# Reordering one static plan: the maxima's combining as its own item, hand-overs steps apart, an earlier first group

## The edit

- `combine` (the minimum over the two halves of the negated maxima) leaves the item `maxima` and becomes an item of its own, right behind the last score unit of its group; `maxima` stays one unit later.
- The opening goes through two chunks before the first load, of one group, and the first score unit; loads 1 to 3, the splitting of the weights and the other six chunks are spread between the 44 score units ahead of the first exp. In the kernel before, four chunks came first, with the loads of four groups behind the second.
- The first 512 rows of x have a DMA and a semaphore of their own. For the first four chunks VectorE applies the layer norm instead of GpSimd.
- In layer A the limbs alternate between two buffers, the second being the rotary product buffers that are idle then. A store is 3 DMAs instead of 6, with the same bytes.
- For projection B, the router's preparation and the head mixing, the steps of a chunk are placed a stated number of units apart, and the rotation, the high limb, the low limb and the store of projection B are items of their own. Projection B now takes 9 units and not 6, so two chunks (and not one) are left for the start of attention B.

```diff
+def staged(at, *stages):
+
+    out = {}
+    for later, item in stages:
+        out.setdefault(at + later, []).append(item)
+    return out
+
+
+def projected_a(c):
+    return [("stats", 0, c), ("apply", 0, c), ("turn", 0, c), ("qk", 0, c, 0),
+            ("v", 0, c), ("store", 0, c)]
+
+
+def projected_b(c, at, pace):
+
+    stages = (("stats", 2, c), ("apply", 2, c), None, ("turn", 2, c), ("qk", 2, c, 0), ("qk", 2, c, 1),
+              ("rotate", 2, c), ("v", 2, c), ("high", 2, c), ("low", 2, c), ("store", 2, c))
+    return staged(at, *((int(k * pace), item) for k, item in enumerate(stages) if item))
+
+
+def prepared(layer, c, at, pace):
+
+    stages = (("stats", layer, c), ("apply", layer, c), None, None, ("turn", layer, c), None, ("logits", layer, c))
+    return staged(at, *((int(k * pace), item) for k, item in enumerate(stages) if item))
+
+
+def mixed_heads(c, at):
+    return staged(at, (0, ("oturn", c)), (3, ("omix", c)))
...
     items = [("scores", unit)]
     if unit % UNITS == 1 and unit % STEPS > 1:
         items.append(("maxima", unit // UNITS - 1))
-    if unit % STEPS == STEPS - 1:
-        items.append(("maxima", unit // UNITS))
+    if unit % UNITS == UNITS - 1:
+        items.append(("combine", unit // UNITS))
     return items
 
...
-    for c in range(4):
-        plan += normed(0, c) + projected(0, c)
-        if c == 1:
-            plan += [("load", n) for n in range(SLOTS)] + [("wsplit",)]
-    rest = [item for c in range(4, CHUNKS) for item in normed(0, c) + projected(0, c)]
-    side = spread(rest, 0, A_LEAD - 4)
+    for c in range(2):
+        plan += projected_a(c)
+    plan += [("load", 0)]
+    rest = [("load", 1)]
+    for c in range(2, CHUNKS):
+        rest += projected_a(c)
+        rest += {2: [("load", 2)], 3: [("load", 3), ("wsplit",)]}.get(c, [])
+    side = spread(rest, 1, A_LEAD - 4)
     for unit in range(A_LEAD):
         plan += scores_of(unit) + side.get(unit, [])
 
-    side = {}
+    side = {60: [("bweights",)]}
     for b in range(2):
         for h in range(HALVES):
-            add_side(side, spread(prepared(1, b * HALVES + h), (b + 1) * NG * UNITS + SUMS_AT + 4 + 8 * h,
-                                  (b + 1) * NG * UNITS + SUMS_AT + 12 + 8 * h))
-    add_side(side, {STEPS - 30: [("chain", 1, 0)], STEPS - 20: [("chain", 1, 1)], 60: [("bweights",)]})
+            add_side(side, prepared(1, b * HALVES + h, (b + 1) * NG * UNITS + SUMS_AT + 5 + 4 * h, 2))
+    add_side(side, {STEPS - 30: [("chain", 1, 0)], STEPS - 20: [("chain", 1, 1)]})
     plan += attention(0, A_LEAD, 1.0, side)
...
-        add_side(side, {at + 11: [("chain", 1, b)]})
+            add_side(side, prepared(1, b * HALVES + h, at + 1 + 4 * h, 0.7))
...
-        work = normed(2, c) + projected(2, c)
         at = (c + 1) * NE + 1
-        if at + 6 < LAYER_UNITS:
-            add_side(side, spread(work, at, at + 6))
+        if at + 9 < LAYER_UNITS:
+            add_side(side, projected_b(c, at, 0.8))
         else:
-            late += work
+            late.append(c)
         if c == 1:
-            add_side(side, {at + 7: [("load", GROUPS + n) for n in range(SLOTS)]})
+            add_side(side, {at + 9: [("load", GROUPS + n) for n in range(SLOTS)]})
...
+    for i, c in enumerate(late):
+        add_side(side, projected_b(c, 4 + 20 * i, 2))
...
+def limb_slot(m, layer, c):
+
+    if layer == 0 and c % 2:
+        return tuple(buf[:, :].bitcast(F32R) for buf in (m.prod_c, m.prod_s))
+    return m.limbs[:, 0, :], m.limbs[:, 1, :]
...
+def early(layer, c):
+    return layer == 0 and c < 4
...
-        for limb, done in ((0, s.high), (1, s.low)):
-            sp.wait_ge(done, n + 1)
-            for i, order in enumerate(((0, 0, 1), (0, 1, 0))):
-                for row in range(PRODUCTS):
-                    if order[row] == limb:
-                        sp.dma_start(m.qk_rows[b, i, row, :, h * CHUNK:(h + 1) * CHUNK].bitcast(F32),
-                                     m.limbs[:, limb, i * CHUNK:(i + 1) * CHUNK].bitcast(F32)).then_inc(s.stored, DMA)
+        rows = m.qk_rows[b].rearrange("c r p s -> (c r) p s")[:, :, h * CHUNK:(h + 1) * CHUNK].bitcast(F32)
+        high, low = (limb.bitcast(F32).rearrange("p (c s) -> p c s", c=2) for limb in limb_slot(m, layer, c))
+        sp.wait_ge(s.high, n + 1)
+        for r in (slice(0, 4, 3), slice(1, 6, 4)):
+            sp.dma_start(rows[r].rearrange("k p s -> p k s"), high).then_inc(s.stored[h], DMA)
+        sp.wait_ge(s.low, n + 1)
+        sp.dma_start(rows[2:5:2].rearrange("k p s -> p k s"), low).then_inc(s.stored[h], DMA)
 
     def load(n):
         layer, b, g = group_of(n)
-        sp.wait_ge(s.stored, DMA * 2 * PRODUCTS * (counts.nth("store", layer * 2, b * HALVES + 1) + 1))
+        for h in range(HALVES):
+            sp.wait_ge(s.stored[h], DMA * STORES * (counts.nth("store", layer * 2, b * HALVES + h) // HALVES + 1))
...
-    def high_limb(layer, c, use):
+    def high_limb(layer, c):
         n = counts.nth("store", layer, c)
-        if n:
-            act.wait_ge(s.stored, DMA * 2 * PRODUCTS * n)
+        held = n - 2 if layer == 0 else n - 1
+        if held >= 0:
+            act.wait_ge(s.stored[held % HALVES], DMA * STORES * (held // HALVES + 1))
         if layer == 0:
-            count = counts.use("qk", layer, c, use)
+            count = counts.use("qk", layer, c, 0)
             act.wait_ge(s.filled[TWO], count + 1)
             source = m.two[count % 2]
         else:
             act.wait_ge(s.rotated, c + 1)
             source = m.prod_c[:, :]
-        act.activation(m.limbs[:, 0, :], source, ACT.Copy).then_inc(s.high, 1)
+        act.activation(limb_slot(m, layer, c)[0], source, ACT.Copy).then_inc(s.high, 1)
...
+    def apply(layer, c):
+        i = counts.nth("apply", layer, c)
+        dve.wait_ge(s.rstd_done, counts.nth("stats", layer, c) + 1)
+        if i >= 2:
+            turned = [item for item in counts.turns if item[0] == "turn"][i - 2]
+            dve.wait_ge(s.filled[ONE], counts.use(*turned) + 1)
+        for t in range(CT):
+            tile = c * CT + t
+            last = dve.tensor_scalar(m.xn[:, i % 2, t * P:(t + 1) * P], m.x[:, tile_cols(tile)],
+                                     m.mean[:, tile:tile + 1], m.rstd[:, tile:tile + 1], ALU.subtract, ALU.mult)
+        last.then_inc(s.xn_done, 1)
...
+        elif kind == "combine":
+            combine(*of)
         elif kind == "maxima":
-            combine(*of)
```

More of the change, by code:

```diff
@@ L58 @@
 LOADS = 2 * GH
+STORES = 3
 ONE, TWO = "one bank", "two banks"
@@ L148, in attention @@
         at.setdefault(step, []).append(unit)
+    add_side(side, {max(at) + 1: [("maxima", base + GROUPS - 1)]})
     items = []
@@ L221, in make_plan @@
         for h in range(HALVES):
-            add_side(side, spread(prepared(1, b * HALVES + h), at + 1 + 4 * h, at + 5 + 4 * h))
-        add_side(side, {at + 11: [("chain", 1, b)]})
+            add_side(side, prepared(1, b * HALVES + h, at + 1 + 4 * h, 0.7))
+        add_side(side, {at + 12: [("chain", 1, b)]})
     late = []
     for c in range(CHUNKS):
-        work = normed(2, c) + projected(2, c)
         at = (c + 1) * NE + 1
-        if at + 6 < LAYER_UNITS:
-            add_side(side, spread(work, at, at + 6))
+        if at + 9 < LAYER_UNITS:
+            add_side(side, projected_b(c, at, 0.8))
         else:
-            late += work
+            late.append(c)
         if c == 1:
-            add_side(side, {at + 7: [("load", GROUPS + n) for n in range(SLOTS)]})
+            add_side(side, {at + 9: [("load", GROUPS + n) for n in range(SLOTS)]})
     begin = 2 * NE + 14
@@ L238, in make_plan @@
     plan += feed_forward(1, side)
-    side = spread(late, 2, 42)
+    side = {}
+    for i, c in enumerate(late):
+        add_side(side, projected_b(c, 4 + 20 * i, 2))
     for b in range(B - 1):
[L242 to L247, removed]
+        begin = (b + 1) * NG * UNITS + SUMS_AT + 4
+        for h in range(HALVES):
+            add_side(side, mixed_heads(b * HALVES + h, begin + 2 * h))
+            if b < 2:
+                add_side(side, prepared(3, b * HALVES + h, begin + 10 + 4 * h, 2))
     add_side(side, {STEPS - 30: [("chain", 3, 0)], STEPS - 20: [("chain", 3, 1)]})
@@ L251, in make_plan @@
     side = {}
-    add_side(side, spread([item for h in range(HALVES) for item in (("oturn", 6 + h), ("omix", 6 + h))], 2, 8))
+    for h in range(HALVES):
+        add_side(side, mixed_heads(6 + h, 2 + h))
     for b in range(2, B):
@@ L255, in make_plan @@
         for h in range(HALVES):
-            add_side(side, spread(prepared(3, b * HALVES + h), at + 1 + 4 * h, at + 5 + 4 * h))
-        add_side(side, {at + 11: [("chain", 3, b)]})
+            add_side(side, prepared(3, b * HALVES + h, at + 1 + 4 * h, 0.7))
+        add_side(side, {at + 12: [("chain", 3, b)]})
     plan += feed_forward(3, side)
@@ L375, in sem @@
         return ctx.enter_context(nc.semaphore(name))
+    s.x_first = [sem(f"x_first{h}") for h in range(HALVES)]
```

(38 more changed lines are left out.)

## The computation

```python
x = x + attn_a(layernorm(x), Wq, Wk, Wv)          # causal: exp(s)/sum over ALL keys, then masked
x = x + ffn(layernorm(x), ...)                    # 8 experts, top 2 by softmax + bias, one shared, SwiGLU
x = x + attn_b(layernorm(x), w_qkv, w_out, b_out) # rotary q and k, full softmax, output projection
x = x + ffn(layernorm(x), ...)                    # the same weights
```

## Baseline

| what | before |
|---|---|
| median time (3 runs) | 2564.66 us |
| lowest, highest run | 2555.61, 2615.72 us |
| profiled execution, its own time | 2579.61 us |
| its span | 2577.6 us |
| mean granted TensorE clock | 0.712 |
| TensorE busy | 2289.0 us (89%) |
| VectorE busy | 1475.0 us (57%) |
| ScalarE busy | 1453.3 us (56%) |
| GpSimd busy | 614.6 us (24%) |
| chain that ended last: TensorE, VectorE, GpSimd | 74%, 13%, 5% |

### One profiled run, no edit

The page is one execution under the profiler, slowest core; times in us unless marked ns, Lnnn a source line. Parts: engine busy times, 40 slices in busy tenths (PEclk is TensorE's granted clock), DMA queues, the critical chain, the costliest instruction groups (busy, mean ns, idle before and its releaser), DMA issues.

```text
span 2577.6 us, 42007 instructions
## 1 busy us (share of the span) xinstructions
PE 2289.0 (89%) x16704; PEld 1014.5 (39%) x16704; DVE 1475.0 (57%) x1761; ACT 1453.3 (56%) x3012; POOL 614.6 (24%) x618
## 2 busy tenths in 40 slices
PE   3379999999999998786889999999999999999888
PEld 2133333333333336654552222332233223325777
DVE  1478786886877822466675555555565555622333
ACT  1127775775776775433345555655565556657656
POOL 4121223233222215744441000010001000001554
PEclk7558786886877879887886555655565556659989
DMA  4310100000000000110010100000000000000000
GB/s 144 117 50 14 37 25 14 15 25 15 15 15 14 2 2 26 52 47 25 25 50 1 38 14 14 14 13 14 13 14 14 13 14 14 2 1 2 13 9 13
DMA packets 38834, 61.75 MB, mean 24 GB/s; under 512 B 5104, under 2 KB 20080, under 8 KB 38512
## 3 DMA queue, kind: packets, MB, share of 16 engines
q1 hardware_dynamic: 38640, 59.08, 6.4%
HBM read 30.74 MB, written 27.26 MB: 23 GB/s over the span
## 4 chain that ended last, share of the span: by engine, by line
PE 74%; DVE 13%; POOL 5%; issue 4%; ACT 2%; SPq 1%; DMA 1%; POOLq 0%; DVEq 0%; ACTq 0%
PE ps_sum L1046 29%; PE ps_two L1002 18%; DVE negmax L838 10%; PE ps_one L1025 6%; PE ps_two L1066 3%; PE ps_sum L1025 3%; PE ps_one L1084 3%; POOL xn L551 3%; PE ps_two L980 2%; PE ps_one L1066 2%; PE ps_two L1015 2%; PE ps_sum L1084 1%; PE ps_sum L1066 1%; POOL x L605 1%; SPq L468 1%
## 5 line engine op out<-in xcount | busy, mean ns | idle before, releaser
L838 DVE TENSOR_REDUCE negmax<-ps_two 128x2 f32<-128x1024 f32 x1024 | 1223.1, 1223 | 571.9 <-PE ps_two L1002 568.3
L700 ACT ACTIVATE probs<-ps_one 128x512 f32<-128x512 f32 x1359 | 769.5, 595 | 390.6 <-PE ps_one L1025 194.6
L1002 PE MATMUL ps_two<-kx,qx 24*128 24x512 f32 x2048 | 653.8, 656 | 81.3 <-DVE negmax L838 44.2
L1046 PE MATMUL ps_sum<-probs,vg 128*9 128x256 f32 (+1 forms) x6144 | 690.0, 536 | 6.9 <-ACT sums L707 5.6
L1025 PE MATMUL ps_one<-qx,kx 26*128 26x512 f32 x1359 | 671.1, 640 | 4.5 <-ACT probs L700 4.5
L700 ACT ACTIVATE probs<-ps_sum 128x512 f32<-128x512 f32 x689 | 410.2, 595 | 191.2 <-PE ps_one L1025 169.4
L1002 PEld LDWEIGHTS ps_two<-kx,qx 24*128 24x128 f32 x2048 | 238.7, 237 | 673.5 <-issue 363.0
L1025 PE MATMUL ps_sum<-qx,kx 26*128 26x512 f32 x689 | 441.8, 641 | 0.0
L605 POOL TENSOR_TENSOR x<-x,scaled 128x512 f32<-128x512 f32 x152 | 194.4, 1279 | 482.6 <-ACT scaled L741 310.7
L1025 PEld LDWEIGHTS ps_one<-qx,kx 26*128 26x128 f32 x1359 | 267.0, 248 | 87.6 <-ACT probs L700 60.1
L588 POOL TENSOR_TENSOR pdiag<-probs,causal 128x512 f32<-128x512 f32 x128 | 163.7, 1279 | 351.9 <-ACT probs L700 332.1
(11 more groups left out here) (121 smaller groups left out, 1634.3 us busy)
## 6 DMA issues: line engine op xcount, KB each, us to landing
qk_rows<-limbs SPq DMA_DIRECT2D x96, 256.0 KB, 2.8
qx<-qk_rows SPq DMA_DIRECT2D x128, 96.0 KB
kx<-qk_rows SPq DMA_DIRECT2D x128, 96.0 KB
qx<-mlimbs SPq DMA_DIRECT2D x256, 4.0 KB
x<-in_x SPq DMA_DIRECT2D x4, 512.0 KB, 6.4
out_dram<-x SPq DMA_DIRECT2D x8, 256.0 KB, 2.3
probs<-in_w SPq DMA_DIRECT2D x2, 512.0 KB, 5.8
attn<-in_rope SPq DMA_DIRECT2D x1, 1024.0 KB, 5.1
```

The costliest lines, as they stand in the source:

```text
L700: act.activation(m.probs[:, blk % PROB_SLOTS, EXP_HEADS[k], :], bank, ACT.Exp, scale=SCALE).then_inc(s.freed[ONE], 1)
L838: dve.tensor_reduce(m.negmax[:, unit // UNITS % 2, half, first:first + NT + 1:NT], ps.rearrange("p (h k) -> p h k", h=2), AX.X, ALU.max, n ...
L1002: last = pe.matmul(slot[:, bank * CHUNK:(bank + 1) * CHUNK], m.qx[rows, n % SLOTS, i * P:(i + 1) * P], m.kx[rows, n % SLOTS, half * CHUNK: ...
L1046: last = pe.matmul(m.acc[32 * h:32 * h + width, q0 - half * CHUNK:q1 - half * CHUNK], w, src, start=j == 0 and part == 0 and k == 0, stop= ...
```

## A guess before measuring

TensorE was taken to bound both attentions, hand-overs between engines the opening and the stretch beside projection B; gains of 40, 35 and 20 us sum to 95, less 20 for the clock, giving 2490 us, range 2440 to 2550.

## On the chip

Run time went down by 12.6%.

The changed kernel takes 2255.77 us (median of 4 runs, 2224.60 to 2266.91) against 2590.19 us for the kernel before, now from 4 runs. The ratio of the timed runs is 0.8735, with a 95% interval from 0.8529 to 0.8940. The forecast was 2490 us.

A forecast was written before the change was run, and what follows sets the result against it.

The forecast's parts named there:

- the clock's sign: Whole kernel: denser TensorE work would be granted a lower clock (0.90 least busy, 0.58 busiest), taking back 20 us.
- The sum of the waits: Idle time before the first exp, ahead of the combined maxima and beside projection B: 95 us gained together.
- Maxima: TensorE's 52.3 us of waits in 32 places: combining placed before one more score reduction gains 35 us.
- Opening: Start of the kernel: first score unit starts near 50 us instead of 86.90, gaining 40 us.
- Projection B: Windows from 1000 to 1300 us: steps placed apart give back a quarter to a third of TensorE's idle time, 20 us.
- At no gain: Attention B: the second late chunk moves about as much work into it as before, gaining nothing.

## Afterwards

### Why the prediction was wrong

The prediction said 2490 us, a gain in three waits (40 us in the opening, 35 at the maxima, 20 beside projection B), less 20 us which a lower clock would take back from a denser TensorE. The direction was right; the measured 2255.77 us lies 184 us below the lower end of the range, 2440.

**The step that failed is the clock's sign.** The prediction read the granted clock of 0.90 where TensorE was least busy and 0.58 where it was busiest, and took it for a price on density. In this kernel it went the other way: the changed TensorE is busy for 91% of the span and not 89, and its clock is 0.815 and not 0.712. The two ends that were compared also differ in their products: the feed-forward's run over 128 rows and 128 columns of the array, attention's mostly over 24 or 26 rows or over 9 columns. With the combining moved out from behind one score reduction and nothing else changed, the kernel fell from 2583.56 to 2401.83 us, although the wait removed was 52.3 us in all. In attention A of the kernel before the clock falls behind the idle stretch of 1.42 us in each group, in 13 of 13 groups that met it at 2.4 GHz, and stays at 1.2 GHz mostly for 14 to 27 us. With the minimum taken one reduction earlier and nothing else changed the stretch is mostly 0.45 to 0.49 us and the clock fell in 3 of 13; in the whole change it fell in 5 of 13.

**The main cause of the measured outcome** is therefore that TensorE spends more of its time at 2.4 GHz: the same 16704 products take 2048.7 us of busy time instead of 2289.0, 240 of the 315 us gained in the span. That the clock is the cause, and not the wait, was shown by leaving the wait in place: with five 128-row products put into it, read by nobody, the kernel before fell from 2581.09 to 2341.04 us, and the clock fell behind none of 13 maxima. With five products of only 24 rows the time fell from 2583.56 to 2559.19, and the clock fell behind 9 of 13 maxima. So it is not idleness alone that brings it down, but too little or too thin work at that place.

The Trainium skill, "TensorE: Matmul & The Clock Gate", section "A second HAM failure mode: psum-queue depth-cycling", says that short idle spells between groups of matmuls can make the gate oscillate between its two rates. The trace of the kernel before agrees: 1.42 us of waiting for the combined maxima, once in each group of some 50 us, went with a fall in all 13 groups of attention A that met it at 2.4 GHz. The wait filled with 24-row products, where TensorE doesn't idle and the clock fell 9 times in 13, shows that an idle spell isn't needed for it.

The same page of the Trainium skill says, in "What's actually happening", that the rate is set by how busy TensorE has been recently. Here the record of busy time doesn't show what decides: between 1400 and 1500 us the changed kernel's TensorE is recorded busy for 99.92 of 100 us, at 0.50.

**The sum of the waits was about right.** Idle time of TensorE fell by 75.2 us, against 95 forecast.
- Maxima, 35 us forecast: the named wait fell from 52.3 to 2.0 us; since a shorter wait for the bank pair took part of its place, idle time fell by 1.1 us a group in attention A. With this part alone the idle time fell by 29.9 us over the span, near the forecast, and the time by 182 us, some five times as much, through the clock.
- Opening, 40 us forecast, 12.9 measured. The first reduction did start 39 us earlier, as argued, but the score units ahead of the first exp now carry two more chunks. The changed kernel with the old order of the opening reached its first exp at 160.5 us, no later than with the new one (163.2), so the 12.9 us come from the two limb buffers, the 3-DMA stores and the separate DMAs of the first rows of x. The term took an earlier start for an earlier end.
- Projection B, 20 us forecast, 39.7 measured in its stage. Of these 19.4 are idle time, as forecast, and the rest is busy time, at a clock of 0.91 and not 0.87 and with 21 of 1466 products fewer. With the old spacing put back this stage took 365.4 us, against 333.1 with the new and 372.8 before.
- "At no gain" for attention B failed most in size: 170.6 us. The prediction gave this stage no term for the clock. With the old spacing put back attention B took 957.9 us and not 837.5, and with the combining put back 1039.1. Both parts are needed there.

**Why attention B moves most.** Before, TensorE stood at 1.2 GHz for most of it (232 us without a break from 1678 us on). In the changed kernel it still does from 1301 to 1635 us, then holds 2.4 GHz for 123 and 215 us. In all eight traces, the one before, the one after and six with parts changed, the 46 rises of the clock in attention B came within 3 us behind the start of a product that uses 128 rows and 128 columns of the array and takes in 128 columns or more: the transposes of a group's sums, the transposing and mixing of the heads, the projection, or the filling over 128 rows. Such a product is no guarantee. Of 200 bursts of them (less than 3 us apart) that began at 1.2 GHz in attention B, 154 had no rise, and in attention A only 8 of 80 rises came so close behind one. Such work comes only once or a few times in a group of attention B, which would make a lost stretch at 2.4 GHz costly; that was not tried by itself. Before, the clock fell behind all 6 maxima in B that it met at 2.4 GHz; after, behind 3 of 10. Which rise takes hold differs from trace to trace. It may be why the runs of one kernel spread so widely where the combining is moved, 2350 to 2471 us with that part alone; one trace a kernel can't show it. Why the clock doesn't rise at every such place, and what precisely the spacing prevents in B, stays open. So does what the limb buffers, the stores and the order of the opening are worth each; together, without the spacing, they added nothing to the moved combining (2422.86 us with them, 2401.83 without, in runs that overlap).

### What to carry to other kernels

Where TensorE is the bound, compare its busy time for the same number of products before looking at its waits, and cut the granted clock into stretches: a mean of 0.7 can be two levels, and one recurring idle stretch of a microsecond or so can go with the fall to the lower. Such a wait can have a price far above its length (here 182 us for 32 waits that come to 52.3 us in all), so the small operation that ends it should stand ahead of the large one in its engine's queue. If it can't be moved, filling it with products over all 128 rows that nobody reads may be worth as much (2341.04 us here); a filling over 24 rows was not (2559.19 us).

### What was not expected of the hardware

- A busy TensorE is not a fast one: 334 us at 1.2 GHz with 6.3 us of idle time (1301 to 1635 us of the changed kernel), and 953 against 595 products in 100 us at the two levels.
- Five products of 512 columns over 24 rows in the wait left the clock falling behind 9 of 13 maxima, five of the same columns over 128 rows behind 0 of 13.
- In attention B every rise of the clock stands behind products that use 128 rows and 128 columns of the array, though most such products there bring none. The timeline of TensorE in attention B of the changed kernel, the eight transposes of a group's sums, and the windows of busy time before and behind them:

```profile
1633.60 1.97 PE L1072 MATMUL ps_two<-ident,sums 128*128 128x128 f32 x8
```

```profile
1625.00:1635.00 10.00, 10.00 (x57) 3.69 (x54) 6.13 (x5) 4.94 (x9) 0.00 (x0) 0.50 0.13 53
1636.00:1646.00 10.00, 10.00 (x110) 3.68 (x114) 8.23 (x8) 9.44 (x19) 0.00 (x0) 1.00 0.00 0
```

TensorE has no idle time in either window, and is at 2.4 GHz from 1635.5 us on.
